# Scan loop of a two-layer Flamingo kernel: the decay goes to PSUM, and the B and C broadcasts share one bank each

### What is the reference?

```python
def step(state, xs):
    d_t, B_t, C_t, u_t = xs
    dA = jnp.exp(d_t[..., None] * A)
    state = state * dA + (d_t * u_t)[..., None] * B_t[:, None, :]
    y_t = jnp.einsum('ben,bn->be', state, C_t)
    return (state, y_t)
xs = (jnp.moveaxis(delta, -1, 0), jnp.moveaxis(Bm, -1, 0), jnp.moveaxis(Cm, -1, 0), jnp.moveaxis(u, -1, 0))
state0 = jnp.zeros((b, DI, DS), delta.dtype)
_, ys = jax.lax.scan(step, state0, xs)
y = jnp.moveaxis(ys, 0, -1)
y = y + D[None, :, None] * u
```

### Which lines change?

ScalarE writes the decay of half h to PSUM bank 2 (h = 0) or 4 (h = 1) in place of SBUF. There is then one buffer for each half and not two, so the exponential of step t waits for the scan of step t - 1. Banks 1 to 4 held two broadcasts of B and two of C; now B has bank 1 and C has bank 3, and a broadcast waits for the last reader of the one before it. At the seam between the two pairs, two broadcasts change their order.

```diff
-        decay = sb("decay", [P, 2, 2, 2, L], on=r3b)
+        def decay_of(h):
+
+            return bank[:, DECAY_BANK[h]].rearrange("p (b l) -> p b l", b=2)
+        DECAY_BANK = (2, 4)
...
             def step(p, t, m, slot):
                 act.wait_ge(s.b_bcast, t + 1)
-                first = isinstance(t, int) and t < 2
-                if not first:
+                if not (isinstance(t, int) and t < 2):
                     act.wait_ge(s.inflow_made, 2 * (t - 1))
-                act.copy(b_sb[:, slot], bank[:, 1 + slot]).then_inc(s.b_copied, 1)
+                act.copy(b_sb[:, slot], bank[:, 1]).then_inc(s.b_copied, 1)
                 for h in range(2):
-                    if not first:
-                        act.wait_ge(s.scanned, 2 * (t - 2) + h + 1)
-                    act.activation(decay[:, slot, h, :, 1:],
+                    if not (isinstance(t, int) and t < 1):
+                        act.wait_ge(s.scanned, 2 * (t - 1) + h + 1)
+                    act.activation(decay_of(h)[:, :, 1:],
                                    delta[:, h, cols(p)].rearrange("p (b l) -> p b l", b=2)[:, :, 1:],
                                    ACT.Exp, scale=a_of[:, h, bass.ds(m, 1), slot]).then_inc(s.decay_made, 1)
...
             def broadcast_b(p, t, m, slot):
-                if not (isinstance(t, int) and t < 2):
-                    pe.wait_ge(s.b_copied, t - 1)
-                pe.matmul(bank[:, 1 + slot], pick[:, bass.ds(m, 1), slot].to_broadcast([P, P]), bcp[:, cols(p)],
+                if not (isinstance(t, int) and t < 1):
+                    pe.wait_ge(s.b_copied, t)
+                pe.matmul(bank[:, 1], pick[:, bass.ds(m, 1), slot].to_broadcast([P, P]), bcp[:, cols(p)],
                           start=True, stop=True).then_inc(s.b_bcast, 1)
 
             def broadcast_c(p, t, m, slot):
-                if not (isinstance(t, int) and t < 2):
-                    pe.wait_ge(s.prod_made, 2 * (t - 1))
-                pe.matmul(bank[:, 3 + slot], pick[:, bass.ds(m + DS // 2, 1), slot].to_broadcast([P, P]), bcp[:, cols(p)],
+                if not (isinstance(t, int) and t < 1):
+                    pe.wait_ge(s.prod_made, 2 * t)
+                pe.matmul(bank[:, 3], pick[:, bass.ds(m + DS // 2, 1), slot].to_broadcast([P, P]), bcp[:, cols(p)],
                           start=True, stop=True).then_inc(s.c_bcast, 1)
...
-                    dve.tensor_tensor_scan(state[:, h], decay[:, slot, h].rearrange("p b l -> p (b l)"),
+                    dve.tensor_tensor_scan(state[:, h], bank[:, DECAY_BANK[h]],
                                            inflow[:, slot, h], 0.0, ALU.mult, ALU.add).then_inc(s.scanned, 1)
...
-                    dve.tensor_tensor(prod[:, slot, h], state[:, h], bank[:, 3 + slot],
+                    dve.tensor_tensor(prod[:, slot, h], state[:, h], bank[:, 3],
                                       ALU.mult).then_inc(s.prod_made, 1)
```

More of the change, by code:

```diff
@@ L1015, in _ @@
             broadcast_b(0, 0, 0, 0)
+            broadcast_c(0, 0, 0, 0)
             broadcast_b(0, 1, 0, 1)
-            broadcast_c(0, 0, 0, 0)
             for p in range(2):
@@ L1034, in _ @@
                     broadcast_b(1, DS, 0, 0)
-                    broadcast_b(1, DS + 1, 0, 1)
                 ysum(p, t0 + DS - 2, 0)
@@ L1038, in _ @@
                     broadcast_c(1, DS, 0, 0)
+                    broadcast_b(1, DS + 1, 0, 1)
                 ysum(p, t0 + DS - 1, 1, stop=True)
@@ L1395, in _ @@
             dve.wait_ge(s.du2_made, 2)
-            dve.memset(decay[:, :, :, :, 0:1].rearrange("p a b c o -> p (a b c) o"), 0.0).then_inc(s.region_free, 1)
+            for h in range(2):
+                ins = dve.memset(decay_of(h)[:, :, 0:1], 0.0)
+            ins.then_inc(s.region_free, 1)
             def step(p, t, slot):
```

### What does the profiler show before the change?

The page is one execution under the profiler, slowest core; times in us unless marked ns, Lnnn a source line. Parts: engine busy times, 40 slices in busy tenths (PEclk is TensorE's granted clock), DMA queues, the critical chain, the costliest instruction groups (busy, mean ns, idle before and its releaser), DMA issues.

```text
span 623.7 us, 8966 instructions
## 1 busy us (share of the span) xinstructions
PE 461.5 (74%) x1925; PEld 298.2 (48%) x1926; DVE 403.1 (65%) x897; ACT 208.6 (33%) x483; POOL 312.8 (50%) x292
## 2 busy tenths in 40 slices
PE   5961756767666689689999999998456776899900
PEld 3410212222222346478888888894233433677700
DVE  4858999999999777923333333344866658454532
ACT  2483344334434141033333333343411130244400
POOL 2137777667777112554444444433777322655163
PEclk9965887787887888979999999999755556899965
DMA  7999700000000070044444444652568700354643
GB/s 209 191 187 187 148 21 0 0 1 0 0 0 0 1 253 0 2 111 136 134 132 128 135 134 129 128 123 85 164 191 245 217 17 2 94 151 135 123 122 101
DMA packets 59632, 64.52 MB, mean 103 GB/s; under 512 B 8542, under 2 KB 53912, under 8 KB 59480
## 3 DMA queue, kind: packets, MB, share of 16 engines
q1 hardware_dynamic: 51256, 41.42, 24.3%
q0 software_dynamic: 8352, 22.82, 15.3%
HBM read 46.65 MB, written 17.56 MB: 103 GB/s over the span
## 4 chain that ended last, share of the span: by engine, by line
PE 51%; POOL 14%; DVE 13%; issue 12%; DMA 5%; ACT 2%; SPq 1%; POOLq 0%; DVEq 0%; ACTq 0%
POOL got L728 8%; PE bank L1249 8%; PE bank L1231 6%; PE bank L1232 5%; POOL inflow L657 5%; PE bank L992 5%; PE bank L1253 5%; PE bank L1218 4%; PE bank L1273 3%; DMA got<-y_rows,row_i 3%; DVE state L1405 3%; PE bank L961 2%; PE bank L1235 2%; PE bank L1099 2%; PE bank L1079 2%
## 5 line engine op out<-in xcount | busy, mean ns | idle before, releaser
L717 POOL DMA_INDIRECT xg<-xn_rows,tok_of x110 | 104.4, 949 | 108.4 <-PE bank L1218 95.5
L657 POOL TENSOR_TENSOR inflow<-du,b_sb 128x512 f32<-128x512 f32 x64 | 109.1, 1733 | 42.9 <-ACT b_sb L801 39.4
L992 PE MATMUL bank<-prod,ident 128*128 128x512 f32 x128 | 80.8, 764 | 53.5 <-DVE prod L1413 53.5
L1405 DVE TENSOR_TENSOR_SCAN state<-decay,inflow 128x512 f32<-128x512 f32 x64 | 115.0, 1835 | 2.0 <-POOL inflow L657 2.0
L728 POOL DMA_INDIRECT got<-y_rows,row_i x64 | 61.6, 963 | 46.9 <-DMA y_rows<-yt 28.0
L1657 DVE COPY yt<-bank 128x256 f32<-128x256 f32 x110 | 46.5, 423 | 58.1 <-PE bank L1232 55.8
L904 ACT COPY xgT<-bank 128x256 f32<-128x256 f32 x110 | 41.1, 373 | 105.9 <-PE bank L1218 105.6
L992 PEld LDWEIGHTS bank<-prod,ident 128*128 128x128 f32 x128 | 25.4, 219 | 93.5 <-DVE prod L1413 84.1
L1249 PE MATMUL bank<-w,xgT 128*128 x316 | 61.7, 318 | 0.0
L1666 DVE TENSOR_TENSOR hid<-bank,b_bc 128x176 f32<-128x176 f32 x79 | 27.0, 342 | 43.8 <-PE bank L1249 43.8
L1498 DVE SCALAR_TENSOR_TENSOR xs<-got,wgt_g,xs 128x256 f32<-128x256 f32 x64 | 31.0, 484 | 32.1 <-DMA got<-y_rows,row_i 30.7
(11 more groups left out here) (217 smaller groups left out, 713.0 us busy)
## 6 DMA issues: line engine op xcount, KB each, us to landing
y_rows<-yt SPq DMA_DIRECT2D x110, 128.0 KB, 1.7
w<-in_L_ffn_rw SPq DMA_DIRECT2D x8, 1408.0 KB, 20.9
b_bc<-in_L_ffn_rb SPq DMA_DIRECT2D x1, 2816.0 KB, 11.3
xn_rows<-xn SPq DMA_DIRECT2D x16, 128.0 KB, 7.9
wgu<-in_L_ffn_Wg SPq DMA_DIRECT2D x4, 512.0 KB, 4.2
wgu<-in_L_ffn_Wu SPq DMA_DIRECT2D x4, 512.0 KB, 4.6
wd<-in_L_ffn_Wd SPq DMA_DIRECT2D x2, 1024.0 KB, 6.7
xg<-xn_rows,tok_of POOLq DMA_INDIRECT x110, 3.2
```

What stands on the lines that cost most here:

```text
L657: pool.tensor_tensor(inflow[:, slot, h], du[:, h, cols(p)], b_sb[:, slot], ALU.mult).then_inc(s.inflow_made, 1)
L717: pool.indirect_dma_start(xg[:, t % R, :], None, ly.rows, bass.IndirectOffsetOnAxis(ap=tok_of[:, t:t + 1], axis=0)).then_inc(lp.gathered[t ...
L992: pe.matmul(bank[:, Y_BANK[p][h]], ident[:], prod[:, slot, h], start=False, stop=stop).then_inc(s.y_summed, 1)
L1405: dve.tensor_tensor_scan(state[:, h], decay[:, slot, h].rearrange("p b l -> p (b l)"), inflow[:, slot, h], 0.0, ALU.mult, ALU.add).then_in ...
```

### What were the times without the change?

| what | value |
|---|---|
| median of 3 runs | 621.65 us |
| profiled execution, its span | 623.7 us |
| VectorE busy, whole span | 403.1 us (65%) |
| VectorE scan, line 1405, 64 times | 115.0 us busy, mean 1835 ns |
| VectorE product, line 1413, 64 times | 40.1 us busy, mean 666 ns |
| GpSimd inflow, line 657, 64 times | 109.1 us busy, mean 1733 ns |
| ScalarE exponential, line 805, 64 times | 44.4 us busy, mean 721 ns |
| ScalarE copy of B, line 801, 32 times | 18.7 us busy, mean 586 ns |
| TensorE sum of products, line 992, 128 matmuls | 80.8 us busy, mean 764 ns |
| TensorE broadcasts of B and C in 60 to 205 us | mean 470 and 453 ns |

### What did the forecast say?

VectorE was taken to bound the scan stage: 2 x 1.12 + 1.17 = 3.4 us a step, 3.65 us with some waiting, 117 us for the stage, 34 us less. That gave 588 us, range 579 to 601 us.

### What happened to the run time?

The kernel now needs 6.5% less time.

The kernel after takes 585.25 us (median of 4 runs, 580.24 to 586.59) against 624.54 us before (median of 4 runs, 621.15 to 627.68): a ratio of 0.9346, 95% interval 0.9285 to 0.9407, or 39.3 us less. (The 621.65 us given for the kernel before at the start is the median of three of these four runs.) The profiled execution's span fell from 623.7 to 584.5 us.

The account below looks back on a forecast made before the run.

Parts of the forecast that it names:

- The reading that scans were held by GpSimd: Scan stage: scan with two SBUF inputs and GpSimd's multiply take turns; with its decay in PSUM the scan is immune.
- The forecast that the 64 scans would take 41 us less of VectorE's time: Scan stage, VectorE: each of 64 scans takes 1.2 us in place of 1.835 us, 41 us less work.
- The single buffers were said to fit: Scan stage: exponential (0.72 us) has 2.3 us between release and need; C broadcast (0.45 us) has two scans.
- The step of 3.65 us: Scan stage: VectorE's 3.4 us a step plus some remaining waiting gives 3.65 us, 117 us for the stage.
- the term for TensorE at the full clock: Scan stage: four matmuls and two broadcasts take 3.1 us a step on TensorE, with the shortest ones.
- the next limit: Scan stage: TensorE limits next, at 4.0 us a step at clock 0.80, 3.1 us with the shortest instructions.
- some waiting: Scan stage: some waiting stays, so a step takes 3.65 us where VectorE's own work is 3.4 us.
- That the granted clock would rise: TensorE in the scan stage: with less idle time its granted clock rises from 0.80.
- The 588 us: Whole kernel: predicted time 588 us, range 579 to 601 us, chance 0.93 of faster by over 1%.
- the forecast gain: Whole kernel: 34 us less, from a scan stage of 117 us in place of 151 us.
- its case for a slower kernel: Scan stage: scans still held, single buffers add some 0.2 us a step, about 628 us; chance of slower 0.03.

### Why was the prediction right?

The cause of the gain: before, a scan with both inputs in SBUF and GpSimd's multiply could not run at the same time, and VectorE, which bounds the scan stage, stood still for part of the time in which its scans are recorded as running. The 64 scans took 115.0 us, and take 75.0 us since one of their inputs comes from PSUM; the kernel fell from 624.54 to 585.25 us. With everything else of the change kept and the decay put back in SBUF, it took 614.31 us, and the stage grew back from 110.9 to 144.4 us (53.7 to 197.4 + 0.7).

- **The reading that scans were held by GpSimd: right, and shown.** Before, a scan took 1191 to 2329 ns and a multiply 1254 to 2268, while the product, with one operand in PSUM, kept to 653 to 689. After, the scans take 1197 to 1241 and the multiplies 1261 to 1278. With the multiply cut to 64 of 512 columns and the decay left in SBUF, the scan took 1214 ns in the mean, so SBUF itself is not slow for it. With the product given two SBUF inputs, its lengths, 661 to 706 ns, became 659 to 1774 ns, while the scans with a PSUM input stayed at 1187 to 1224. The Trainium skill, page "SBUF — State Buffer", section "Who interferes with whom", says that a VectorE instruction with two SBUF inputs contends with a GpSimd instruction that reads SBUF, and that one with at most one SBUF input, outside certain fast modes, doesn't. The runs agree on both, for a scan and for a product. The Trainium skill's "SBUF — State Buffer", section "Summary: rules for kernel authors", also says that of two such instructions the second to issue is blocked until the first has finished. The trace agrees as far as it shows: before, the longest scan was 1.14 us over the shortest, within the 1.25 us of a free multiply.
- **The forecast that the 64 scans would take 41 us less of VectorE's time: right.** Measured were 40.0 us, and the stage shrank from 151.6 to 110.9 us.
- **The single buffers were said to fit: right.** The step is 3.42 us with one decay buffer and one bank for each broadcast, and 3.43 us in the kernel before with the multiply cut to 64 columns, which has two of each. VectorE shows no idle time in either. The exponential is done in time: 0.69 us of work in the 2.2 us between the scan that frees its bank and the scan that needs it.
- **The step of 3.65 us: too long by 0.23 us, or 7 us over 32 steps, because the term for TensorE at the full clock was too large.** The prediction took TensorE for the next limit: it added the lengths of four matmuls and two broadcasts to 4.0 us a step at the clock of before, or 3.1 us with the shortest ones, and left some waiting for that. But the records of matmuls that follow each other overlap. After the change one lasts 0.592 us in the median, four in a row take 1.88 us, and all of a step's work on TensorE takes 2.33 us (86.74 to 89.07 us) of a step of 3.42 us. So at the full clock TensorE was not near being the limit, and VectorE shows no wait for it. That the granted clock would rise was right (0.80 in 80 to 100 us before, 1.00 after), and it mattered: before, a step's work that ran mostly at 1.2 GHz took 4.11 us (84.50 to 88.61 us), close to the 4.0 us of the prediction and more than the new step. The stage took 110.9 us and not 117.
- **The 588 us lay nearer to 585.25 us than the forecast gain to the measured one, and that is luck.** The forecast was 34 us less, counted from 621.65 us, the median of three runs; measured were 39.3 us less, counted from 624.54 us, the median of four. From 624.54 us the same forecast gives 590.5 us. What lies before the stage and behind it took 472.1 us (623.7 - 151.6) before and 473.6 us (584.5 - 110.9) after. Among the profiles of kernels that differ only in the scan this part varies from 467.4 to 473.6 us, so no cause is read into the 1.5 us.
- **What was not foreseen: the new waits alone are worth 10 us as long as scans can be held.** The prediction gave them a price of 0.2 us a step in its case for a slower kernel. With the decay in SBUF and all the new waits, the kernel was 10 us faster than before (614.31 against 624.42). The kernel before with one decay buffer in SBUF for each half took 616.73 against 625.2; with one bank for each broadcast and two decay buffers, 626.9 against 625.2. So it is the wait of the exponential: with that wait alone the stage took 144.1 us, with all the new waits 144.4, and before 151.6. These 7.2 to 7.5 us are the part that is explained; 1 to 3 us of the gains lie outside the stage and stay open. ScalarE copies the next B behind it, and so GpSimd starts at a fixed place in VectorE's step, where only one of the two scans is held (4.46 us a step). Without that wait GpSimd runs ahead in bursts and holds both in some steps (4.42 us for a pair of scans, against 3.36 with one held and 2.34 with none). Once no scan can be held, there is nothing left for this wait to save: it does not add to the 39.3 us.

### What carries over to other kernels?

Where VectorE bounds a stage and GpSimd works beside it, compare the shortest and the median length of the same VectorE instruction: if they differ by about one GpSimd instruction while instructions with a PSUM operand keep their length, move one of the two SBUF inputs to PSUM, even at the price of a single buffer, as long as the producer still fits between release and need. The clash itself shows as idle time on no engine, so busy shares and waits don't reveal it. If the operand can't move, fix when GpSimd starts: a wait that puts its work on instructions that don't clash gained 1.1% here, though it only took freedom away.

### What did the runs show of the hardware?

- A held VectorE instruction is recorded as busy: VectorE was 100% busy in 80 to 100 us both before, with 18 instructions, and after, with 24.
- TensorE's granted clock did not follow its busy time. In 80 to 100 us it was busy for 13.81 us before, at 0.80, which is part of the time at 1.2 GHz and the rest at 2.4 GHz, and for 13.90 us after, at 1.00. Before, the sum of products at 84.50 us came after 2.07 us without a matmul, and its four matmuls took 3.25 us:

```profile
84.50 3.25 PE L992 MATMUL bank<-prod,ident 128*128 128x512 f32 x4 [2.07 <-DVE prod L1413]
...
87.98 0.63 PE L986 MATMUL bank<-bcp,eye 128*128 128x512 bf16 x1
```

After, the pause in that stretch is 1.12 us, and the same four take 1.88 us:

```profile
86.74 0.39 PE L989 MATMUL bank<-bcp,eye 128*128 128x512 bf16 x1 [1.12 <-DVE prod L1418]
86.97 1.88 PE L995 MATMUL bank<-prod,ident 128*128 128x512 f32 x4
88.69 0.38 PE L983 MATMUL bank<-bcp,eye 128*128 128x512 bf16 x1
```

The higher clock is not the cause of the gain, though the new step may need it: at the lower one a step's work on TensorE took some 4.1 us before (84.50 to 88.61 us), and no run holds the clock down to show what that would cost the kernel after. Before, VectorE had no idle time that a faster TensorE could have removed. The mean clock of a stretch can also change without the step: with the decay back in SBUF and the single buffers kept, it went from 0.91 to 0.69 between two stretches, and the step stayed at 4.46 us in both:

```profile
80.00:100.00 20.00, 11.19 (x26) 4.18 (x27) 20.00 (x20) 8.95 (x14) 17.72 (x10) 0.91 0.00 0
100.00:120.00 20.00, 15.15 (x28) 5.45 (x27) 20.00 (x18) 8.48 (x13) 18.00 (x10) 0.69 0.00 0
```

The kernel before with the short multiply had 1.00 in 80 to 160 us with its step of 3.43 us, so the high clock came with the short step there too, with the decay in SBUF.
- ScalarE's exponential of 510 columns took 721 ns in the mean into SBUF and 690 ns into PSUM, and the scan took 1214 ns in the mean from SBUF when almost nothing held it (the run with the short multiply) and 1218 ns from PSUM: the move itself costs neither engine anything.
